# Four-layer cross-attention: a reordered start, half of the keys placed by transfers, query stacks of the last attention on VectorE

### What does this kernel compute?

```python
x = L0(x, ctx)   # per head (d=8): a = softmax(q k^T); mean = a v; std = sqrt(relu(a v^2 - mean^2)); out = norm(x)*std + mean
x = L1(ctx, x)   # 16 heads (d=16): queries from x, keys and values from concat([ctx, x]) (256 keys);
                 # masked softmax; out_w + residual; rmsnorm; MLP with gelu
x = L2(x, ctx)   # two cross-attentions (16 heads, d=128) with layer norms, then an MLP
x = L3(x, ctx)   # layer norm; 16 heads (d=16), 128 keys, masked softmax; c_proj + residual; layer norm; MLP
return x
```

### What does the change do?

Four things. (1) At the start the other seven sequences come in four pairs of transfers with a semaphore each, most of them and the loads of rows and identity behind the first key blocks; the mask is loaded earlier and its first eighth is made apart; the second mask and a GpSimd memset come later. (2) In `L1` and `L3`, `pk` makes the key stack of one head group of two alone; the other group's rows are moved into `ks` by SyncE's transfers (`key_rows`) straight from `dk`, three parts for each of two heads, and in two of four steps also two mask rows. (3) The score of the moved half waits for these (`rows_moved`). (4) In `L3`, VectorE copies the query stack in place of ScalarE.

```diff
-    "L1": dict(iters=4, keys=256, units=2, key_tiles=2, stack_a=3, stack_d=2),
-    "L3": dict(iters=4, keys=128, units=1, key_tiles=1, stack_a=2, stack_d=1),
+    "L1": dict(iters=4, keys=256, units=2, key_tiles=2, stack_a=2, stack_d=1),
+    "L3": dict(iters=4, keys=128, units=1, key_tiles=1, stack_a=1, stack_d=2),
...
-    prep = {"L1": [(0, "pq", 0), (1, "pk", 0), (2, "pk", 1)], "L3": [(0, "pq", 0), (0, "pk", 0)]}[ph]
-    dense = {"L1": [(1 * 4 + 3, "dk", 0), (2 * 4 + 1, "dq", 0), (2 * 4 + 3, "dk", 1), (3 * 4 + 3, "dv", 0), (4 * 4 + 3, "dv", 1)],
-             "L3": [(2 * 2 + 1, "dk", 0), (2 * 2 + 1, "dq", 0), (4 * 2 + 1, "dv", 0)]}[ph]
+    prep = {"L1": [(0, "pq", 0), (1, "pk", 0)], "L3": [(0, "pq", 0), (0, "pk", 0)]}[ph]
+    dense = {"L1": [(1 * 4 + 3, "dk", 0), (2 * 4 + 1, "dq", 0), (3 * 4 + 1, "dk", 1), (3 * 4 + 3, "dv", 0), (4 * 4 + 3, "dv", 1)],
+             "L3": [(1 * 2 + 1, "dk", 0), (2 * 2 + 1, "dq", 0), (4 * 2 + 1, "dv", 0)]}[ph]
...
+            def key_rows(ph, s):
+                a, c = A[ph], ATT[ph]
+                it, m = divmod(s, STEPS)
+                n = 2 * c["keys"]
+                to = ks[ph][s % 2][:, 2 * n:4 * n]
+                if s < 2:
+                    sp.wait_ge(a["mask"], 1)
+                    sp.wait_ge(g_setup, (2 if ph == "L1" else 4) + s)
+                else:
+                    sp.wait_ge(a["sm"], 2 * c["units"] * (s - 1))
+                blocks = to.rearrange("p (m h n) -> p h m n", m=2, h=2).bitcast(F32)
+                if m < 2:
+                    for j in range(2):
+                        sp.dma_start(blocks[64 * j + 48:64 * j + 49, j, :, 0:P],
+                                     mb13[0:1, 2 * it * P:(2 * it + 2) * P].rearrange("p (m n) -> p m n", m=2).bitcast(F32))\
+                          .then_inc(ks_in[s % 2], 16)
+                sp.wait_ge(a["dense"], dense_at(ph, it, "dk", m // 2 if ph == "L1" else 0))
+                for j in range(2):
+                    r = 32 * ((2 * m + 1) % 4) + 16 * j
+                    for part in range(3):
+                        sp.dma_start(blocks[64 * j + 16 * part:64 * j + 16 * part + 16, j, :, :],
+                                     dense_keys(ph, part // 2, it, m)[r:r + 16, :].rearrange("p (m n) -> p m n", m=2).bitcast(F32))\
+                          .then_inc(ks_in[s % 2], 16)
...
             sp.dma_start(w0.rearrange("p a b -> p (a b)"), packs[STORED_AT["L0w0"]][:, 0:3 * P]).then_inc(l0w_in, 16)
+            sp.dma_start(mt8[:, :, :].rearrange("p b d -> p (b d)"), mask_t[0].partition_broadcast(P)).then_inc(c_in, 16)
...
                             key_blocks(i)
+                            if i == 1:
+                                sp.dma_start(row[:, :, :].rearrange("p r d -> p (r d)"), rows[0].partition_broadcast(P)).then_inc(d_in, 16)
+                                sp.dma_start(ident[:, :], ident_in).then_inc(d_in, 16)
+                                sp.dma_start(mraw3[:, :], mask_s3).then_inc(d_in, 16)
+                            if 1 <= i <= 3:
+                                more_inputs(i)
+                            if i == 4:
+                                pack(PACK_AT["L1att0"])
+                                pack(PACK_AT["L1att1"])
...
                 if n == 1:
-                    sp.dma_start(row[:, :, :].rearrange("p r d -> p (r d)"), rows[0].partition_broadcast(P)).then_inc(d_in, 16)
-                    sp.dma_start(ident[:, :], ident_in).then_inc(d_in, 16)
-                    sp.dma_start(mraw3[:, :], mask_s3).then_inc(d_in, 16)
-                    both_inputs(1, B, x_in)
+                    more_inputs(0)
...
                     if ph == "L1":
+                        if r == 1:
+                            rows_moved(pe, ph, s)
...
                         for g in range(2):
+                            if r == 0 and g == 1:
+                                rows_moved(pe, ph, s)
...
+                elif e == "pq" and ph == "L1":
+                    j_skip()
                 elif e == "pq":
-                    j_skip()
+                    if i >= 2:
+                        dve.wait_ge(a["sm"], 2 * U * (i - 1))
+                    nc.vector.tensor_scalar(qs[:, i % 2, :], j_take(), C("ones1"), None, ALU.add).then_inc(a["stD"], 1)
...
+            key_mask(slice(0, D))
             take("L0sel0")
...
+            pool.wait_ge(w_lo[0], 1)
             link(nc.gpsimd.memset(va.rearrange("p a t h c -> p (a t h c)"), 0.0))
```

More of the change, by code:

```diff
@@ L112, in first_order @@
             put(16 * b - 12, "dl", b)
-            put(16 * b + 1, "dv", b)
-            put(16 * b + 4, "vq", b)
+        put(16 * b + (1 if b else 4), "dv", b)
+        put(16 * b + (4 if b else 5), "vq", b)
         if b:
@@ L147, in first_order @@
         (units[-1] if units else head).append(e)
-    for tick, e in zip((130, 131, 133, 145, 147, 134, 135, 137), head, strict=True):
+    for tick, e in zip((130, 131, 133, 145, 147, 134, 135), head, strict=True):
         put(tick, *e, st="L1")
@@ L155, in first_order @@
     yield ("L0", "pp", 1)
-    for e in ("dv", "vq", "xs"):
-        yield ("L0", e, 0)
+    yield ("L0", "xs", 0)
     for u in range(max(at) + 1):
@@ L203, in att_order @@
     if ph == "L3":
-        put(6, "nT", "L3n1", 2)
-        put(10, "nT", "L3n1", 3)
+        put(7, "nT", "L3n1", 2)
+        put(11, "nT", "L3n1", 3)
         yield ("dk", 0, 0)
@@ L539, in build @@
         col_in, l0w_in = sem("columns_loaded"), sem("l0_weights_loaded")
-        x0_in, x_in = sem("first_sequence_loaded"), sem("other_sequences_loaded")
+        x0_in = sem("first_sequence_loaded")
+        x_in = [sem(f"sequences_loaded_{n}") for n in ("1", "2_3", "4_5", "6_7")]
         rowb_in = sem("second_rows_loaded")
@@ L564, in build @@
         kb_in = [sem(f"L0_key_blocks_moved{i}") for i in range(2)]
+        ks_in = [sem(f"key_rows_moved{i}") for i in range(2)]
         L = {n: sem(f"L2_{n}") for n in ("qk", "v", "sm", "mx", "ex", "rc", "nm", "tm", "teA", "teD", "pm", "ch", "cl", "acc")}
@@ L584, in copied, with dense_keys, rows_moved @@
                 eng.wait_ge(A[ph]["teD"], i - i // n)
+        def dense_keys(ph, part, it, m):
+            return dk[part][:, m // 2, :] if ph == "L1" else dk[part][:, m // 2, (it % 2) * D:(it % 2 + 1) * D]
+        def rows_moved(eng, ph, s):
+            before = 0 if ph == "L1" else 6 * 2 * STEPS + 2 * 4
+            eng.wait_ge(ks_in[s % 2], 16 * (before + 6 * (s // 2 + 1) + 2 * (s // STEPS + 1)))
         def taken(eng, name):
@@ L620, in both_inputs, with more_inputs @@
                 sp.dma_start(XH[:, b0:b1, :], ctx_in[b0:b1].rearrange("b p d -> p b d")).then_inc(s, 16)
+            def more_inputs(g):
+                both_inputs(max(2 * g, 1), 2 * g + 2, x_in[g])
             def key_blocks(s):
@@ L640, in _ @@
             sp.dma_start(w0.rearrange("p a b -> p (a b)"), packs[STORED_AT["L0w0"]][:, 0:3 * P]).then_inc(l0w_in, 16)
+            sp.dma_start(mt8[:, :, :].rearrange("p b d -> p (b d)"), mask_t[0].partition_broadcast(P)).then_inc(c_in, 16)
             sp.dma_start(col[:, :], cols).then_inc(col_in, 16)
             sp.dma_start(pt[0:1, 2, 0:2 * P], inds).then_inc(c_in, 16)
-            sp.dma_start(mt8[:, :, :].rearrange("p b d -> p (b d)"), mask_t[0].partition_broadcast(P)).then_inc(c_in, 16)
             sp.dma_start(pt[0:1, 3:6, :].bitcast(I32).rearrange("p a b -> p (a b)")[:, 0:B * P], mask_s2).then_inc(c_in, 16)
@@ L655, in _ @@
                             pack(PACK_AT["L1sel1"])
-                if not name.startswith("L1sel"):
+                for ph in ATT:
+                    if name == ph + "w2_0":
+                        for s in range(4 * STEPS - 2):
+                            key_rows(ph, s)
+                    if name == ph + "w2_1":
+                        for s in range(4 * STEPS - 2, 4 * STEPS):
+                            key_rows(ph, s)
+                if not name.startswith(("L1att", "L1sel")):
                     pack(n)
@@ L716, in norm_step @@
                     pe.wait_ge(x0_in, 32)
-                    pe.wait_ge(x_in, 32)
+                    pe.wait_ge(x_in[k], 32)
                 elif name == "lat":
@@ L740, in dense @@
                     dst = bank[:, s * D:(s + 1) * D]
+                    if e == "dk" and ph == "L1":
+                        dst = bank.rearrange("p (m s n) -> p s m n", m=2, s=2)[:, s, :, :]
                     for f in range(KT):
@@ L777, in prep @@
                                                     start=i == 0, stop=i == 1)
-                    j_full(last, (a["stA"], nA * s + 1))
+                    j_full(last, (a["stA"], nA * s + 1) if ph == "L1" else (a["stD"], nD * s + 1))
                     return
[L780 to L788, removed]
+                g = 2 * m
+                dst = bank[:, 0:2 * ATT[ph]["keys"]]
+                for i in range(2):
+                    nc.tensor.matmul(dst, sel[:, 4 * (g % 4) + 2 + i, :], dense_keys(ph, i, it, m), start=i == 0, stop=False,
```

(50 more changed lines are left out.)

### What did one profiled run look like?

One profiled execution on the slowest core, in us unless ns is written; L12 is line 12 of the kernel. 1 busy time (PEld: TensorE's weight loads), 2 busy tenths in 40 slices (PEclk: granted clock), 3 DMA queues, 4 the chain that ended last, 5 costly groups with the idle time before them and its releaser, 6 DMA issues.

```text
span 1197.3 us, 23845 instructions
## 1 busy us (share of the span) xinstructions
PE 1066.7 (89%) x8224; PEld 942.0 (79%) x8224; DVE 745.9 (62%) x1778; ACT 731.6 (61%) x2114; POOL 319.3 (27%) x433
## 2 busy tenths in 40 slices
PE   3899897799978999999998979999999779788788
PEld 3677676677758989999997869999998779666588
DVE  5777685778886645555555645555555576666773
ACT  2577775778875445666665556666665543688852
POOL 5234333765440012211111103111111121243410
PEclk8899999999989999999999999999999989899999
DMA  6111111000001021111001111100111100100000
GB/s 196 25 29 45 41 28 38 2 2 1 19 2 63 19 88 45 46 44 45 24 27 62 45 38 52 43 27 24 42 45 39 51 36 1 36 2 19 19 10 27
DMA packets 20412, 43.32 MB, mean 36 GB/s; under 512 B 3395, under 2 KB 10949, under 8 KB 20294
## 3 DMA queue, kind: packets, MB, share of 16 engines
q1 hardware_dynamic: 20294, 41.80, 10.4%
HBM read 36.54 MB, written 1.05 MB: 31 GB/s over the span
## 4 chain that ended last, share of the span: by engine, by line
PE 67%; DVE 13%; ACT 10%; issue 7%; POOL 1%; DMA 1%; SPq 0%; DVEq 0%; ACTq 0%; POOLq 0%
PE ps L702 14%; PE ps L704 14%; PE ps L703 14%; PE ps L926 4%; PE ps L902 4%; PE ps L1054 3%; ACT pt L1185 2%; PE ps L830 2%; PE ps L911 2%; PE ps L1041 1%; DVE nm L1715 1%; PE ps L1032 1%; PE ps L853 1%; PE ps L783 1%; DVE nmax L1523 1%
## 5 line engine op out<-in xcount | busy, mean ns | idle before, releaser
L1766 POOL TENSOR_TENSOR pt<-pt,prec 128x256 f32<-128x256 f32 (+1 forms) x224 | 180.9, 808 | 640.6 <-DVE prec L1592 501.5
L1240 ACT ACTIVATE pt<-ps,nmax 128x129 f32<-128x129 f32 x256 | 92.1, 366 | 100.7 <-DVE nmax L1584 99.9
L702 PE MATMUL ps<-rs 128*128 128x256 f32 x480 | 143.7, 299 | 4.4 <-DVE rs L1606 3.4
L1381 DVE TENSOR_TENSOR rs<-wraw,rs 128x256 fp32r<-128x256 f32 (+2 forms) x116 | 68.1, 589 | 123.4 <-ACT rs L1109 122.9
L704 PE MATMUL ps<-rs 128*128 128x256 f32 x480 | 136.8, 285 | 0.0
L703 PE MATMUL ps<-rs 128*128 128x256 f32 x480 | 136.7, 285 | 0.0
L1185 ACT ACTIVATE pt<-ps,nmax 128x256 f32<-128x256 f32 (+1 forms) x256 | 105.0, 422 | 43.2 <-DVE nmax L1523 35.2
L702 PE MATMUL ps<-ht,rs 128*128 128x256 f32 (+1 forms) x304 | 107.4, 353 | 9.4 <-DVE X L1545 2.7
L703 PE MATMUL ps<-ht,rs 128*128 128x256 f32 (+1 forms) x304 | 100.9, 332 | 0.0
L704 PE MATMUL ps<-ht,rs 128*128 128x256 f32 (+1 forms) x304 | 100.8, 332 | 0.0
L702 PEld LDWEIGHTS ps<-rs 128*128 128x128 f32 x480 | 92.6, 193 | 7.6 <-DVE rs L1606 5.3
(11 more groups left out here) (203 smaller groups left out, 3055.1 us busy)
## 6 DMA issues: line engine op xcount, KB each, us to landing
wraw<-in_packs SPq DMA_DIRECT2D x52, 512.0 KB, 3.4
rs<-rs SPq DMA_DIRECT2D x128, 32.0 KB, 1.8
bvr<-in_l2rows SPq DMA_DIRECT2D x16, 256.0 KB, 4.5
row<-in_rows SPq DMA_DIRECT2D x2, 640.0 KB, 4.7
XH<-in_packs SPq DMA_DIRECT2D x2, 512.0 KB, 3.8
out<-X SPq DMA_DIRECT2D x4, 256.0 KB, 2.1
X<-in_x SPq DMA_DIRECT2D x1, 896.0 KB, 8.6
XH<-in_ctx SPq DMA_DIRECT2D x1, 896.0 KB, 10.8
```

The source lines that it names most:

```text
L702: nc.tensor.matmul(dst, w[0], m[1], start=start, stop=False)
L1240: last = nc.scalar.activation(prob[:, g % 3, k * D:k * D + P + 1], ps[:, S_BANK + g % 2, k * D:k * D + P + 1], ACT.Exp, bias=nmax[:, g % 4 ...
L1381: last = nc.vector.tensor_tensor(dst[1], src, f32(dst[0]), ALU.subtract)
L1766: nc.gpsimd.tensor_tensor(pr, pr, prec[:, u % 4, 0:nh].unsqueeze(2).broadcast_to([P, nh, keys]), ALU.mult)\
```

### How fast was the old version?

| | us |
|---|---|
| median of 3 runs | 1200.11 (1197.36 to 1200.18) |
| profiled execution, own time | 1199.05 |
| its span | 1197.3 |
| PE / VectorE (DVE) / ScalarE (ACT) / GpSimd (POOL) busy over the span | 1066.7 / 745.9 / 731.6 / 319.3 |

### Faster or slower?

The edit hardly moved the run time (-0.43%).

The changed kernel takes 1197.51 us (median of 20 runs, 1190.04 to 1201.17) against 1201.57 us (1197.36 to 1207.51): ratio 0.9957, 95% interval 0.9943 to 0.9972, so some 5 us faster (the two medians are 4.1 us apart). The direction was right, the 20 us were not there.

A forecast was written before the change was run, and what follows sets the result against it. PE, VectorE and ScalarE were taken as near full in the second attention, ScalarE as fullest in the last. Start 5, second attention 8 and last attention 7 us made 20 off 1200.11, so 1180; predicted 1181 us, between 1171 and 1193.

The forecast's parts named there:

- the 20 us: Whole kernel: the summed gain of start, second attention and last attention, taken off 1200.11 us.
- The last attention, 7 us expected: Last attention, sixteen steps: ScalarE loses 1.07 us of copies a step, VectorE and waits then limit; 0.45 us a step.
- The rival, transfers as the new limit: Attentions: 1.5 us of new waiting on each of 32 steps, 48 us, giving about 1228 us; chance 0.06 slower.
- the issue of six to eight transfers a step: Second attention: 0.58 us of issue each, 3.5 to 4.6 us a step, about 2 us to land; they fit.
- The second attention, 8 us expected: Second attention, sixteen steps: fewer selection matmuls and copies, about 0.6 us a step, 9.4 us counted and 8 taken.
- The start, 5 us expected: Kernel start, first score: 3.5 us from earlier key-block transfers and 1.5 us from mask and order.

### Why was the prediction right in direction and wrong in size?

**The main cause.** The prediction expected 20 us and 5.2 us came (ratio 0.9957). Most of what is missing, 10.9 of 15 us, went to the query-stack copy of the last attention: moved from ScalarE to VectorE, it made that attention slower, which left little of what the second attention and the moved keys won. VectorE takes such copies only behind the next score unit's maximum. Until then the query stack holds one of the two PSUM banks that PE's dense projections and stacks share, and the dense matmul that needs the bank waits: 8.1 us in 56 us of trace (2.2 us before the change), 0.83 us in the step shown by the line "1085.59 0.39 PE L753 ... [0.83 <-DVE rs L1560]", where the bank was filled at 1082.15, VectorE reduced its maximum at 1084.13 and copied at 1084.82. With this copy alone put back on ScalarE the kernel took 1185.24 us (ratio 0.9866), 11 us less than the changed kernel by the ratios, and the last attention 83.8 us where the changed kernel takes 94.9 and the kernel before 91.3. With the copy left on VectorE but taken ahead of the maximum it took 1187.32 us (0.9879) and 85.3 us. The engine and the copy's length, 0.72 to 0.74 us, are the same in that run; only its place in the order differs, and PE's wait for the copy is down to 1.8 us.

This agrees with the Trainium skill, page "PSUM — Partial Sum Buffer", section "Engine vs sequencer instructions": the queues of ScalarE, VectorE and GpSimd are strict first in, first out, and matmuls start and complete in program order. In the trace VectorE's copy starts 0.69 us behind the start of the maximum ahead of it in the list, and PE's matmuls stand still for 0.83 us behind the one that waits.

**The last attention, 7 us expected.** This is the step that failed. The prediction priced the copy as busy time: 0.7 us off ScalarE, the fullest engine there (47.3 of 56 us, with PE at 45.7), 0.69 us onto VectorE, which had room. It did not ask when VectorE comes to it and what the bank holds up meanwhile, though the list of put-off events was in the kernel's text. In place of 7 us won, some 3 us were lost there (ratio 0.9957, against 0.9931 with that attention as before), which is about 10 of the 15 us that are missing. The other half was right: moving half of the keys was worth 7.8 us there (ratio 0.9866 with moved keys and the query copy on ScalarE).

**The rival, transfers as the new limit.** It did not come. The prediction's other outcome was that the transfers of key rows hold up the scores of the last attention, at a price of 48 us, which counts 32 steps where the last attention has sixteen. No wait of PE for a transfer is listed in the changed kernel's two attentions, and the kernel with the copy back on ScalarE, 1185.24 us, has the same transfers (one wait of a matmul for them, 0.3 us). That the issue of six to eight transfers a step fits in held.

**The second attention, 8 us expected.** Right in mechanism and nearly in size: its stretch fell from 149.35 to 142.52 us in the profiles, 6.8 us, and the start and this attention together gave 8.3 us by the ratio (0.9931 with the last attention as before). Selection matmuls and copies about halved in number at a nearly unchanged time each (435, 695 and 594 ns, against 436, 695 and 586). From 240 to 330 us the busy time of PE, VectorE and ScalarE fell together, from 83.0, 73.1 and 73.3 us to 81.2, 68.4 and 70.6 us, with 43 maxima in these 90 us against 42.

**The start, 5 us expected.** The first score did come 5.4 us earlier. The step that failed is that this would reach the end: the start alone gave a ratio of 0.998 (0.9955 to 1.0005), 2.4 us at its middle, and in its trace the third product with the values stood at 66.88 us against 66.87 us. Of the 5.3 us by which the first score was early in that run, 2.0 us were left at the third pair of maxima (25.82 against 27.80 us): VectorE does there a row addition, a copy of the identity matrix and some 2 us of mask work that stood ahead of the first score, and it waited 1.02 us for loads that the change put behind the first key blocks. 1.6 us were left when the first product with the values started; it took 3.29 us instead of 1.93 us, at a granted clock of 0.79 instead of 1.00 from 40 to 48 us, and the second product started at 56.80 against 56.78 us. These shares are read from traces; they were not separated by a run.

**The range, 1171 to 1193 us, did not hold 1197.51 us.** With the query copy left on ScalarE the rest of the change lies at 1185 us, inside it. The direction held because the second attention and the moved keys won more than the copy lost.

### What carries over to other kernels?

When a PSUM eviction (the copy of a bank that matmuls filled) moves to another engine, price not its length but when that engine's list reaches it, and who needs the bank until then: here an engine with room was the wrong one by 11 us, and one event's place in its order gave 9.4 us of it back. Taking work off all engines that are near full passed through for the most part, as in the second attention (6.8 of the 8 us expected); an earlier first score did not, at the start, where the work and the loads moved out of its way stood on the path right behind it.

### What was not expected of the hardware?

At the start of the kernel, where PE works in pieces, the low stretches of TensorE's clock moved and did not become fewer: from 16 to 48 us the mean granted clock was 0.79 before and in the changed kernel. In the kernel before it was 0.50 (the level of 1.2 GHz) from 20 to 24 us, after PE had done nothing from 16 to 20 us, and 1.00 (2.4 GHz) from 40 to 48 us; in the changed kernel it was 0.50 from 28 to 32 us, after PE had been busy 1.41 of 4 us, and 0.57 from 40 to 48 us, between the two levels as a mean. So the first product with the values, 1.93 us before, fell into a low stretch and took 3.64 us.

SyncE issued six transfers of key rows in 3.92 us where it did not wait and two of mask rows in 1.32 us, 0.65 us each, and 6 to 8 of them a step hid behind steps of some 5.6 us (the last attention with the query copy on ScalarE) and 9 us (the second attention).
